# Last stage of a GNN and MoE block: one-hots by one compare per chunk from a table with gaps, every second gathered chunk multiplied whole in float32

### What does this kernel compute?

```python
def _spmm_plus_eye(rows, cols, vals, X):
    msgs = vals[:, None] * X[cols]
    agg = jax.ops.segment_sum(msgs, rows, num_segments=N)
    return agg + X

def _L0_gnn_ref(feature, rows, cols, vals, W1, W2, gamma, beta):
    out = _spmm_plus_eye(rows, cols, vals, feature @ W1)
    out = _batchnorm_relu(out, gamma, beta)
    return _spmm_plus_eye(rows, cols, vals, out @ W2)

def _moe(tokens, router_w, w1, b1, w2, b2):      # router in float32, top 2 of 8
    ...
    for e in range(E):
        h = jax.nn.gelu(tokens @ w1[e] + b1[e], approximate=False)
        out = out + combine[:, e:e + 1] * (h @ w2[e] + b2[e])
    return out

x = x + _L0_gnn_ref(_layernorm(x), src, dst, edge_weight, W1, W2, gamma, beta)
x = x + _L0_ffn_ref(_layernorm(x)[None], router_w, w1, b1, w2, b2)[0]
```

### Which lines change?

It takes every second main chunk whole where it was every third, with the two waits that follow from that, and writes each one-hot by its own compare from a table that has a gap after every five numbers.

```diff
 def whole2(c):
-    return c % 3 == 2
+    return c % 2 == 1
...
         tab3 = tabT[:, 0:3 * NCF].rearrange("p (c k) -> p c k", k=3)
+        gapL = tabT[:, 5160 - R // 5 * IOW:5160].rearrange("p (a b) -> p a b", b=IOW)[:, :, 0:5]
...
             s = split_upto(c, whole2) - 1 - HR2
             if s >= 0:
-                e.wait_ge(g_mm, place_of(3 * (s // 2) + s % 2) + 1)
+                e.wait_ge(g_mm, place_of(2 * s) + 1)
...
-                e.tensor_scalar(B.S2t[b % 2][:, :], iota_f[:, 0:R], tailD[:, b:b + 1], None, ALU.is_equal).then_inc(g_sel, 1)
+                e.tensor_scalar(B.S2t[b % 2][:, :].rearrange("p (a b) -> p a b", b=5), gapL, tailD[:, b:b + 1], None, ALU.is_equal).then_inc(g_sel, 1)
             elif k % HG == 0:
                 if hot_group(o) >= NHG:
                     e.wait_ge(g_mm, place_of(HG * (hot_group(o) - NHG + 1) - 1) + 1)
-                e.tensor_tensor(B.S2[hot_group(o) % NHG][:, :].rearrange("p (k f) -> p k f", k=HG),
-                                iota_f[:, 0:R].rearrange("p (o f) -> p o f", o=1).broadcast_to([P, HG, R]),
-                                tab3[:, m:m + HG, 1:2].broadcast_to([P, HG, R]), ALU.is_equal).then_inc(g_sel, 1)
+                S = B.S2[hot_group(o) % NHG]
+                for i in range(HG):
+                    h = e.tensor_scalar(S[:, i * R:(i + 1) * R].rearrange("p (a b) -> p a b", b=5), gapL, tab3[:, m + i, 1:2], None, ALU.is_equal)
+                h.then_inc(g_sel, 1)
...
             if gathered:
+                own.done(e.tensor_copy(gapL, iota_f[:, 0:R].rearrange("p (a b) -> p a b", b=5)))
+                e.wait_ge(own.s, own.n)
                 for c in range(LEAD):
                     dve_prepare(e, B, c)
```

### What does the profiler show before the change?

The page is one execution under the profiler, slowest core; times in us unless marked ns, Lnnn a source line. Parts: engine busy times, 40 slices in busy tenths (PEclk is TensorE's granted clock), DMA queues, the critical chain, the costliest instruction groups (busy, mean ns, idle before and its releaser), DMA issues.

```text
span 4626.6 us, 83922 instructions
## 1 busy us (share of the span) xinstructions
PE 3828.6 (83%) x26914; PEld 3346.5 (72%) x26914; DVE 3301.2 (71%) x8596; ACT 2957.3 (64%) x6463; POOL 2841.5 (61%) x2961
## 2 busy tenths in 40 slices
PE   1688888888789998965688888888888888888888
PEld 1688788778677777744577777777777777777778
DVE  8788888888688888855466666666666666666656
ACT  3688888889777777753455555555555555555555
POOL 0477777767566565646666666666666666666551
PEclk9999999999899999976798998988998989999989
DMA  8788888888799898963333333333333333333221
GB/s 237 278 315 309 310 316 308 304 316 293 272 308 305 296 315 292 311 189 116 93 98 101 107 100 98 106 98 99 108 101 102 106 100 108 102 102 106 79 82 30
DMA packets 308791, 857.91 MB, mean 185 GB/s; under 512 B 47937, under 2 KB 133018, under 8 KB 305852
## 3 DMA queue, kind: packets, MB, share of 16 engines
q0 software_dynamic: 140032, 442.58, 29.1%
q1 hardware_dynamic: 166148, 396.53, 26.8%
q10 hardware_dynamic: 2172, 13.35, 0.8%
HBM read 545.71 MB, written 306.56 MB: 184 GB/s over the span
## 4 chain that ended last, share of the span: by engine, by line
PE 54%; DVE 16%; issue 12%; ACT 8%; another core or an unknown queue 4%; DMA 4%; POOL 2%; SPq 0%; ACTq 0%; DVEq 0%; POOLq 0%
PE ps L1765 11%; PE ps L1744 10%; PE ps L1635 4%; PE ps L1464 3%; PE ps L893 2%; DVE S L1410 2%; PE ps L1639 2%; PE ps L1637 2%; PE ps L894 2%; PE ps L862 2%; DMA L<-msgd 2%; PE ps L851 2%; ACT A L959 2%; DVE low L1414 2%
## 5 line engine op out<-in xcount | busy, mean ns | idle before, releaser
L1550 POOL DMA_INDIRECT G<-h,tabT x1440 | 1461.7, 1015 | 828.8 <-issue 383.3
L1843 ACT ACTIVATE ps<-ps,b1T 128x500 f32<-128x500 f32 (+1 forms) x432 | 266.8, 618 | 780.4 <-remote 462.9
L959 ACT ACTIVATE A<-ps,A 128x256 f32<-128x256 f32 x1728 | 689.4, 510 | 83.1 <-PE ps L894 78.7
L1010 POOL DMA_INDIRECT msgd<-A,tabT x432 | 551.5, 1277 | 285.9 <-ACT A L959 169.8
L1616 ACT ACTIVATE gH<-G,tabT 128x256 fp32r<-128x256 f32 x960 | 449.0, 500 | 186.8 <-remote 64.1
L1994 DVE SCALAR_TENSOR_TENSOR X<-ps,X 125x256 f32<-125x256 f32 x800 | 347.0, 477 | 283.2 <-remote 239.5
L893 PE MATMUL ps<-winH,DT 128*128 128x256 f32 x1728 | 474.2, 306 | 51.8 <-issue 18.5
L1596 DVE SCALAR_TENSOR_TENSOR gL<-G,tabT,gH 128x256 fp32r<-128x256 f32 x960 | 442.3, 479 | 80.7 <-ACT gH L1616 52.8
L894 PE MATMUL ps<-winL,DT 128*128 128x256 f32 x1728 | 437.3, 285 | 0.0
L1637 PE MATMUL ps<-gH,s 128*125 128x256 f32 x1067 | 349.8, 329 | 63.1 <-issue 30.6
L893 PEld LDWEIGHTS ps<-winH,DT 128*128 128x128 f32 x1728 | 333.8, 193 | 60.6 <-issue 37.7
(11 more groups left out here) (333 smaller groups left out, 11094.8 us busy)
## 6 DMA issues: line engine op xcount, KB each, us to landing
L<-msgd SPq DMA_DIRECT2D x400, 520.0 KB, 5.6
A<-sbd SPq DMA_DIRECT2D x54, 861.0 KB
msgd<-A SPq DMA_DIRECT2D x100, 325.0 KB
G<-h,tabT POOLq DMA_INDIRECT x1440
winR<-h SPq DMA_DIRECT2D x108, 128.0 KB
A<-in_x SPq DMA_DIRECT2D x10, 1120.0 KB
h<-A ACTq DMA_DIRECT2D x10, 1120.0 KB
acc<-h SPq DMA_DIRECT2D x10, 1120.0 KB
```

The source lines that it names most:

```text
L959: e.activation(M[:, n, 0:F], psum[4 + v % 4][:, (n % 2) * F:(n % 2 + 1) * F], ACT.Identity, scale=M[:, n, F + 2:F + 3]).then_inc(evc, 1)
L1010: e.indirect_dma_start(msgd, bass.IndirectOffsetOnAxis(ap=idxI[g % 4][:, t:t + 1], axis=0), msg[g % 3][:, t * 4 * RW:(t + 1) * 4 * RW], No ...
L1550: e.indirect_dma_start(B.G[c % GRL], None, of, bass.IndirectOffsetOnAxis(ap=tab3[:, m, 0:1].bitcast(I32), axis=0)).then_inc(gatl[c % GRL], 16)
```

### How long did it take before?

| What | Value |
|---|---|
| Time, median of 3 runs | 4248.89 us (4247.68 to 4255.1) |
| Profiled execution, span | 4626.6 us (its own time is not recorded apart from the span) |
| Busy share of the span | PE 83%, weight loads 72%, DVE 71%, ACT 64%, POOL 61% |
| Gather stage, about | from 2000 us to the end |
| L1584, one-hots of four chunks, 2600 to 4400 us | 289 times, median 670 ns |
| L1596, remainder `gL` of one split chunk, whole span | 960 times, 479 ns each |
| L1637 and L1639, split matmuls, whole span | 1067 times each |

### Did it help?

Faster: a run takes 1.5% less time than it did.

The changed kernel takes 4189.84 us (median of 4 runs, 4180.14 to 4200.1) against 4249.96 us before (4 runs): a ratio of 0.9852, 95% interval 0.9837 to 0.9866, so about 63 us faster. 4293 us was forecast, with 4262 to 4318 as the range.

A forecast was written before the change was run, and what follows sets the result against it. The prediction took TensorE to bound the gather stage. About 40 of 53 us more TensorE work, plus a few for VectorE's longer bursts ahead of the expert adds, gave 4249 + 44 = 4293 us, range 4262 to 4318.

The forecast's parts named there:

- TensorE bounds the gather stage: In the gather stage, TensorE was taken as the limit: busy 522.71 of 600 us, VectorE 387.52, no other engine nearer.
- A whole chunk costs TensorE 0.20 us more than a split one, 53 us in all: On TensorE, a whole chunk costs 0.43 us against 0.23 split; 267 changed chunks add 53 us, about 40 counted.
- VectorE gets 36 us more work, mostly in its idle time: On VectorE, 267 fewer remainders save 128 us, dearer one-hots add 164 us over 400 groups: about 36 us net.
- GpSimd gathers the same rows: On GpSimd, the gathers of the stage fetch the same rows as before; no time was added or taken off.
- The way to the other side that was named: Whole matmuls fill TensorE's gaps, one fewer VectorE step shortens expert waits: 4245 us; chance of within 0.2%: 0.08.

### Why was the prediction wrong?

The kernel got 63 us faster (ratio 0.9852, 95% interval 0.9837 to 0.9866) because GpSimd's gathers set the pace of the last stage, and the change made them shorter: 60.4 us less of gather time in all, and 62.3 us less between the first and the last gather. The one-hot compare had two SBUF inputs and held back gathers that started beside it; the new one has one input and does not. With the new compares alone the kernel was 39 us faster (ratio 0.9908, 0.9872 to 0.9943); with the whole change, but two SBUF inputs in each new compare, only about 18 us faster (0.9958, 0.9932 to 0.9985).

- **The step that failed: "TensorE bounds the gather stage".** It was read from busy shares: TensorE 523 us of 600, VectorE 388 as the next. GpSimd, with 394, stands above VectorE in the same row and was passed over. In a second trace of the kernel before, TensorE is at 93% and GpSimd at 77%, and GpSimd still sets the pace: its gathers stand 0.30 us apart at the least, so 0.96 us of work takes 1.26 us of its time, and none waits longer than that. Without 1600 of the experts' matmuls, an estimated 189 us of TensorE work, the changed kernel took 4175 us in one run instead of 4190. A busy TensorE stretched here to fill the time that the gathers gave it.

- **The trace it was read from did not show the kernel as it runs.** Its span is 9% over the measured time, and the GpSimd waits in it, from 2600 to 4400 us, name TensorE:

```profile
POOL G L1550 <- issue: 247.4, 811, 0.4
POOL G L1550 <- PE ps L1635: 140.8, 57, 27.5
```

  The second line speaks for a TensorE that keeps GpSimd waiting; in the second trace no gather of a 1200 us stretch waited so. The first line, 811 gaps of at most 0.4 us, 0.305 on average, was there to be read: it is the fixed gap, and with it the 390 gathers of the 600 us read take 513 us instead of 394, next to TensorE's 523.

- **A whole chunk costs TensorE 0.20 us more than a split one, 53 us in all.** The size was right (0.44 against 0.24 us in the trace after), but it fell into time that TensorE had to spare: with whole chunks alone the kernel took 4247.3 us against 4255.2, not slower.

- **VectorE gets 36 us more work, mostly in its idle time.** Right in size: its busy time went from 3345.4 to 3385.6 us, 40 more.

- **"GpSimd gathers the same rows", so nothing changes there.** The rows are the same, but not the time of a gather. Of the gathers from 2400 to 3600 us in the second trace that had the old compare running 0.2 us after their start, the mean length was 1.22 us (122 of them); beside the new compares it was 0.96 (181). Beside the remainder step, whose inputs `G` and `gH` are also both in SBUF, it was 1.07 before and 1.06 after; beside the expert accumulation, which reads one input from PSUM, 0.97. It is the two SBUF inputs and not the kind or the size of the operation: 112 gathers of the second trace of before began under a VectorE operation of the old compare's kind and size (`tensor_tensor`, 128x500) with one of its inputs in PSUM, and took 0.96 us.

- **The way to the other side that was named**, whole matmuls falling into gaps and an end at 4245 us, is about what the whole chunks alone gave. It missed the compares.

The rule behind it stands in the Trainium skill, page "SBUF — State Buffer", section "Who interferes with whom": "A DVE instruction with two SBUF inputs contends with a GpSimd instruction that reads SBUF". By that rule an indirect gather, which reads its row numbers from SBUF, is held under the old compare and under the remainder but not under a single-input compare; the traces agree, with 1.22, 1.07 and 0.96 us. The same section of the Trainium skill counts operations in a two-port mode among those that contend. In one run the new compares read the plain row of numbers instead of the table with gaps. These shorter compares (297 against 333 ns) are the candidates, though no run shows which of them ran in such a mode; gathers beside them took 0.985 us against 0.961 with the gap, and the time was the same (ratio 0.9854 against 0.9852).

TensorE's granted clock is no rival for the gain, although its mean was 0.968 in the trace after and 0.956 in the second one before. With the new compares alone the kernel was 39 us faster at 0.952 to 0.957, where the runs of the kernel before had 0.949 to 0.958; with the whole chunks alone it was 8 us faster at 0.958 to 0.965.

Open is the share of the whole chunks. Alone they gave 8 us, on top of the new compares about 24 us (from 0.9908, with an interval of 15 us to either side, to 0.9852). In the traced executions 20 us of the second difference lie ahead of the first gather, in stages that the change does not touch. From the first gather to the end the whole chunks saved 2 us alone (2263.5 to 2261.5) and 14 on top of the new compares (2217.2 to 2203.6). What the gathers took over their median fell by 7 and by 6 us: with fewer remainder steps fewer gathers are stretched, in both. The rest was not tried apart.

### What carries over to other kernels?

Compare engines by the time from one start to the next, not by busy time: an engine with a fixed gap at every instruction can be the pace at 77% busy, while one at 93% has room. Where GpSimd's indirect gathers set the pace, look at what VectorE runs beside them, and give it operations with one SBUF input and a scalar in place of two SBUF inputs, even if they are more and take longer. Check a trace's span against the measured time first; when they differ by 9%, read who waits for whom from another trace.

### What did the runs show of the hardware?

- A gather was held up by an operation with two SBUF inputs that was running as the gather began. From 2400 to 3600 us in the second trace of the kernel before, 310 gathers had the old one-hot compare or a remainder step running 0.1 us after their start; they took 1.13 us on average, up to 1.60. For 281 others such an operation began only later: 0.96 us, none over 1.01. The 319 with none took 0.96 as well.
- Such a gather ended 0.83 us after the end of that operation (median of the 310). So under one compare of 0.67 us a gather took 1.46 us, and under four in a row, 0.88 us together, 1.74.
- Cutting the two-input compare in four freed little: in the same 1200 us, with every second chunk whole, the gathers that began under a compare took 34 us over the median in all with one compare for four chunks, and 29 us with four.
- The gap between gathers was 0.30 us, at most 0.32, in this stretch of all seven traces taken after the first.
